# Shared expert of a mixture-of-experts layer: from token tiles against resident weights to blocks of 512 tokens against streamed weight chunks

### Which function is being tuned?

```python
# x = x + MIX*sigmoid(si + sj + b) + (1-MIX)*layernorm(x), then with h = layernorm(x):
router_logits = h @ gate_w.T                               # 16 experts
topk_w, topk_idx = top_k(softmax(router_logits), 4)        # weights normalised to sum 1
shared = silu_mul(h @ shared_gate_up.T, 1408) @ shared_down.T   # hidden width 1408
shared = shared * sigmoid(h @ shared_gate_vec.T)
sparse = sum over the 4 chosen experts of cw * (silu_mul(h @ expert_gate_up.T, 352) @ expert_down.T)
x = x + shared + sparse
```

### What does the change do?

The shared expert gets a stage of its own, and the 16 experts keep the old code. The tokens form four blocks of 512, and the hidden width 1408 forms 11 chunks of 128. For each of the 44 pairs of a block and a chunk (a slot, s), the chunk's weights are loaded from DRAM, split by ScalarE and VectorE, and used as the stationary operand (128x128) of gate and up, past which the block's 512 transposed tokens are moved. The product then has the hidden width on partitions, so it is split and used directly as the stationary operand of down, whose sums over the 11 chunks stay in four PSUM banks, one per token tile of the block. At a block's end VectorE scales the sums, adds the tokens and a plain DMA stores the rows. The router becomes matmuls of its own with the router weights stationary (8 of 512 columns per block) and four small transposes of the logits per block. At the head, the four token tiles of the first block are prepared together, and the norms of the later blocks are spread over the slots. SBUF is laid out by hand so that buffers of both stages share addresses.

```diff
+SI = 1408
...
+BLOCKS = B
+GROUP = TILES // BLOCKS
+BLOCK = S
+SCH = SI // P
+SLOTS = BLOCKS * SCH
+RING = 3
...
-        ps_ht = [bank("ps_ht0"), bank("ps_ht1")]
-        ps_g, ps_u = bank("ps_g"), bank("ps_u")
-        ps_y = [bank("ps_y0"), bank("ps_y1")]
-        ps_at, ps_r = bank("ps_at"), bank("ps_r")
...
+        ps_sy = [bank(f"ps_sy{j}") for j in range(GROUP)]
+        ps_gu = [bank(f"ps_gu{j}") for j in range(3)]
+        ps_tr = bank("ps_tr")
...
+            def load_chunk(s):
+                if s >= RING:
+                    sp.wait_ge(shlo_done, PARTS * (s - RING + 1))
+                c = s % SCH
+                sp.dma_start(sh_stage[:, s % RING, :], sh[c * P:(c + 1) * P, :]).then_inc(sh_in[s % RING], 16)
...
-            def store_ht(t):
-                sp.wait_ge(ht_kept, t + 1)
-                sp.dma_start(ht_dram[t * P:(t + 1) * P, :], ht_ring[:, t % 2, :]).then_inc(ht_out[t % 2], 16)
...
-            def load_ht(s, b):
-                if not isinstance(s, int) or s >= TILES + 2:
-                    sp.wait_ge(htlo_done, s - 1)
-                    alone(sp)
-                sp.dma_start(h_ring[:, b, :], ht_dram[bass.ds(tile_of(s) * P, P), :]).then_inc(h_in[b], 16)
...
+            def store_out(t):
+                sp.wait_ge(out_ready, t + 1)
+                sp.dma_start(out[t * P:(t + 1) * P, :], rows_of(t)).then_inc(out_st[t // GROUP], 16)
...
+            def shared_hi(s):
+                act.wait_ge(sh_in[s % RING], (s // RING + 1) * 16)
+                for part in range(PARTS):
+                    if s >= RING and part == PARTS - 1:
+                        act.wait_ge(down_done, GROUP * (s - RING + 1))
+                    elif s >= RING:
+                        act.wait_ge(up_done, s - RING + 1)
+                    nc.scalar.activation(wsh_part(s, part, 0), sh_stage[:, s % RING, part * H:(part + 1) * H],
+                                         ACT.Copy).then_inc(shhi_done, 1)
...
+            def shared_silu(s):
+                act.wait_ge(gate_done, s + 1)
+                at_least(act, atlo_done, s - 1)
+                nc.scalar.activation(sact[:, s % 2, :], ps_gu[2 * s % 3][:, :], ACT.Silu).then_inc(silu_done, 1)
+            def shared_at_hi(s):
+                act.wait_ge(prod_done, s + 1)
+                at_least(act, down_done, GROUP * (s - 1))
+                nc.scalar.activation(sat[:, s % 2, 0, :], sact[:, s % 2, :], ACT.Copy).then_inc(athi_done, 1)
...
-            def keep_first(s, b):
-                act.wait_ge(down_done, s + 1)
-                act.wait_ge(x1_out[s // GROUP], GROUP * 16)
-                nc.scalar.activation(acc[:, bass.ds(s * H, H)], ps_y[b][:, :], ACT.Copy).then_inc(acc_done, 1)
...
+            def shared_lo(s, parts=range(PARTS)):
+                for part in parts:
+                    dve.wait_ge(shhi_done, PARTS * s + part + 1)
+                    v.tensor_tensor(wsh_part(s, part, 1), sh_stage[:, s % RING, part * H:(part + 1) * H],
+                                    wsh_part(s, part, 0), ALU.subtract).then_inc(shlo_done, 1)
...
+            def shared_product(s):
+                dve.wait_ge(silu_done, s + 1)
+                dve.wait_ge(up_done, s + 1)
+                v.tensor_tensor(sact[:, s % 2, :], sact[:, s % 2, :], ps_gu[(2 * s + 1) % 3][:, :],
+                                ALU.mult).then_inc(prod_done, 1)
+            def shared_at_lo(s):
+                dve.wait_ge(athi_done, s + 1)
+                v.tensor_tensor(sat[:, s % 2, 1, :], sact[:, s % 2, :], sat[:, s % 2, 0, :],
+                                ALU.subtract).then_inc(atlo_done, 1)
...
+            def keep_out(t):
+                dve.wait_ge(down_done, GROUP * ((t // GROUP + 1) * SCH - 1) + t % GROUP + 1)
+                v.scalar_tensor_tensor(out=rows_of(t), in0=ps_sy[t % GROUP][:, :], scalar=sgate[:, t:t + 1],
+                                       in1=rows_of(t), op0=ALU.mult, op1=ALU.add).then_inc(out_ready, 1)
...
-            def accumulate(s, b):
-                dst = acc[:, bass.ds(tile_of(s) * H, H)]
-                dve.wait_ge(down_done, s + 1)
-                dve.wait_ge(acc_done, s)
-                v.tensor_tensor(dst, ps_y[b][:, :], dst, ALU.add).then_inc(acc_done, 1)
-            def accumulate_last(s, b):
-                accumulate(s, b)
-                dst = acc[:, bass.ds(tile_of(s) * H, H)]
-                dve.wait_ge(acc_done, s + 1)
-                v.tensor_scalar(dst, dst, sgate[:, bass.ds(tile_of(s), 1)], None, ALU.mult).then_inc(scaled_acc, 1)
...
+            def router(b):
+                pe.wait_ge(htlo_done, (b + 1) * GROUP)
+                pe.wait_ge(rwlo_done, 1)
                 for k in range(KC):
-                    at = base + (k * GU_ROOM + off)
+                    pe.matmul(ps_tr[:, :], rw_both[:, k, :], sht[:, b % HT_SLOTS, 0, k, :], start=k == 0, stop=False)
+                    ins = pe.matmul(ps_tr[:, :], rw_hi[:, k, :], sht[:, b % HT_SLOTS, 1, k, :], start=False,
+                                    stop=k == KC - 1)
...
+            def transpose_logits(b):
+                pe.wait_ge(lgt_kept, b + 1)
+                for j in range(GROUP):
+                    ins = pe.transpose(ps_tr[:, j * RT_LO * 2:(j + 1) * RT_LO * 2],
+                                       lg_t[0:RT_LO * 2, j * P:(j + 1) * P], ident[0:RT_LO * 2, 0:RT_LO * 2])
+                ins.then_inc(lg_done, 1)
...
+            def gate_or_up(s, part, done):
+                b = s // SCH
+                dst = ps_gu[(2 * s + part) % 3]
+                for k in range(KC):
                     ks = slice(k * P, (k + 1) * P)
-                    ins = three(dst[:, 0:I + more], ht_hi[:, b, ks], ht_lo[:, b, ks],
-                                weights[:, bass.ds(at, I + more)], weights[:, bass.ds(at + UNIT_W, I + more)],
+                    h_hi, h_lo = sht[:, b % HT_SLOTS, 0, k, :], sht[:, b % HT_SLOTS, 1, k, :]
+                    ins = three(dst[:, :], wsh_part(s, part, 0)[:, ks], wsh_part(s, part, 1)[:, ks], h_hi, h_lo,
                                 k == 0, k == KC - 1)
                 ins.then_inc(done, 1)
...
+            def shared_down(s):
+                pe.wait_ge(atlo_done, s + 1)
+                pe.wait_ge(shlo_done, PARTS * (s + 1))
+                b, c = s // SCH, s % SCH
+                for j in range(GROUP):
+                    if c == 0 and b > 0:
+                        pe.wait_ge(out_ready, (b - 1) * GROUP + j + 1)
+                    js = slice(j * P, (j + 1) * P)
+                    ins = three(ps_sy[j][:, :], sat[:, s % 2, 0, js], sat[:, s % 2, 1, js], wsh_part(s, 2, 0),
+                                wsh_part(s, 2, 1), c == 0, c == SCH - 1)
+                    ins.then_inc(down_done, 1)
...
+            for s in range(SLOTS):
+                b = s // SCH
+                if s % SCH == 0:
+                    pe.wait_ge(htlo_done, (b + 1) * GROUP)
+                pe.wait_ge(shlo_done, PARTS * s + 1)
+                at_least(pe, prod_done, s - 1)
+                gate_or_up(s, 0, gate_done)
+                for g, base in BASE.items():
+                    if s == base + 7:
+                        pe.wait_ge(logits_kept, g)
+                        transpose_rows(g * GROUP)
+                    if s == base + 8:
+                        transpose_rows(g * GROUP + 2)
+                pe.wait_ge(shlo_done, PARTS * s + 2)
+                at_least(pe, silu_done, s)
+                gate_or_up(s, 1, up_done)
+                for g, base in BASE.items():
+                    if s == base + 7:
+                        transpose_rows(g * GROUP + 1)
+                    if s == base + 8:
+                        transpose_rows(g * GROUP + 3)
+                for g, first in ROUTER_AT.items():
+                    if s == first:
+                        router(g)
+                    if s == first + 1:
+                        transpose_logits(g)
+                if s == COUNTS_AT:
+                    pe.wait_ge(logits_kept, BLOCKS)
+                    count_tokens()
+                if s > 0:
+                    shared_down(s - 1)
...
-            def add_shared(t):
-                pool.wait_ge(scaled_acc, t + 1)
-                pool.dma_start(out[bass.ds(t * P, P), :], acc[:, bass.ds(t * H, H)],
-                               accum_op=ALU.add).then_inc(shared_out, 16)
```

More of the change, by code:

```diff
@@ L50, with build @@
 GUESS = float(0x5F3759DF)
[L51 to L55, removed]
-SLOT_COLS = SLOT_TILES + 2
[L59 to L65, removed]
+SLOT_COLS = SLOT_TILES + 2
+BASE = {1: 0, 2: 4, 3: 8}
+ROUTER_AT = {0: 0, 1: 9, 2: 13, 3: 17}
+COUNTS_AT = 21
+WALK_AT = 34
+UNIT0_AT = 35
+def build(nc, x, ctx_t, w_ij, bias, gate_t, sh, gu, dn, out):
     h_dram = nc.dram_tensor("h_rows", [TOKENS + P, H], F32, kind="Internal").ap()
-    ht_dram = nc.dram_tensor("h_transposed", [TOKENS, H], F32, kind="Internal").ap()
     slots_dram = nc.dram_tensor("slot_rows", [SLOT_COLS * P, 2], I32, kind="Internal").ap()
@@ L324, in _ @@
```

(279 more changed lines are left out.)

702 lines of the change are left out of this document (276 added, 426 removed).

### What does the profiler show before the change?

One profiled execution on the slowest core, in us unless ns is written; L12 is line 12 of the kernel. 1 busy time (PEld: TensorE's weight loads), 2 busy tenths in 40 slices (PEclk: granted clock), 3 DMA queues, 4 the chain that ended last, 5 costly groups with the idle time before them and its releaser, 6 DMA issues.

```text
span 953.2 us, 21706 instructions
## 1 busy us (share of the span) xinstructions
PE 917.9 (96%) x5296; PEld 848.5 (89%) x5297; DVE 468.7 (49%) x957; ACT 382.7 (40%) x695; POOL 338.7 (36%) x413
## 2 busy tenths in 40 slices
PE   5599999999999999999999999999999999999994
PEld 4589899999999999999999999999999999999993
DVE  6876545556765655444544244443344334444221
ACT  5555455322422233222454345454445444554331
POOL 3321210000007775213344444444444444444442
PEclk9999999999999999999999999999999999999998
DMA  8543242311111154644775576764676566674443
GB/s 327 195 169 115 108 159 60 114 41 44 45 35 44 45 147 125 111 81 87 161 176 121 124 168 168 168 165 85 164 169 164 97 155 173 161 175 77 78 77 45
DMA packets 57535, 117.31 MB, mean 123 GB/s; under 512 B 9440, under 2 KB 9472, under 8 KB 57504
## 3 DMA queue, kind: packets, MB, share of 16 engines
q0 software_dynamic: 20896, 43.24, 25.7%
q1 hardware_dynamic: 35024, 70.57, 22.9%
q10 hardware_dynamic: 1584, 3.15, 0.9%
HBM read 80.60 MB, written 36.33 MB: 123 GB/s over the span
## 4 chain that ended last, share of the span: by engine, by line
PE 92%; DVE 4%; DMA 2%; issue 1%; ACT 1%; SPq 0%; POOL 0%; POOLq 0%; ACTq 0%; DVEq 0%
PE ps_y L960 10%; PE ps_y L961 10%; PE ps_y L962 10%; PE ps_g L960 9%; PE ps_g L962 9%; PE ps_g L961 9%; PE ps_u L960 9%; PE ps_u L961 9%; PE ps_u L962 9%; PE ps_at L990 5%; PE ps_ht L973 4%; DMA acc<-in_x 1%; DVE stats L537 1%; DVE acc L559 1%; DVE rstd L581 1%
## 5 line engine op out<-in xcount | busy, mean ns | idle before, releaser
L615 DVE TENSOR_TENSOR at_lo<-ps_at,at_hi 128x384 fp32r<-128x384 f32 x136 | 75.9, 558 | 344.8 <-ACT at_hi L394 344.2
L960 PE MATMUL ps_u<-weights,ht_hi 128*128 (+1 forms) x544 | 187.4, 344 | 0.0
L960 PE MATMUL ps_g<-weights,ht_hi 128*128 (+2 forms) x544 | 184.8, 340 | 1.4 <-DVE act_buf L621 0.7
L1176 POOL DMA_INDIRECT out_rows<-y_ring,scatter_row x72 | 114.3, 1587 | 200.3 <-ACT y_ring L413 128.2
L961 PE MATMUL ps_g<-weights,ht_hi 128*128 (+2 forms) x544 | 177.3, 326 | 0.0
L962 PE MATMUL ps_g<-weights,ht_lo 128*128 (+2 forms) x544 | 177.2, 326 | 0.0
L961 PE MATMUL ps_u<-weights,ht_hi 128*128 (+1 forms) x544 | 176.1, 324 | 0.0
L962 PE MATMUL ps_u<-weights,ht_lo 128*128 (+1 forms) x544 | 176.0, 323 | 0.0
L960 PE MATMUL ps_y<-weights,at_hi 128*128 (+3 forms) x408 | 162.1, 397 | 2.4 <-DVE at_lo L615 1.9
L961 PE MATMUL ps_y<-weights,at_hi 128*128 (+3 forms) x408 | 161.0, 395 | 0.0
L962 PE MATMUL ps_y<-weights,at_lo 128*128 (+3 forms) x408 | 159.9, 392 | 0.0
(11 more groups left out here) (156 smaller groups left out, 1237.5 us busy)
## 6 DMA issues: line engine op xcount, KB each, us to landing
stage<-in_gu SPq DMA_DIRECT2D x80, 352.0 KB, 4.9
h_ring<-h_transposed SPq DMA_DIRECT2D x48, 256.0 KB, 2.7
stage<-in_dn SPq DMA_DIRECT2D x40, 256.0 KB, 4.3
out_rows<-acc SPq DMA_DIRECT2D x16, 256.0 KB, 2.3
h_rows<-hn_ring SPq DMA_DIRECT2D x16, 256.0 KB, 2.0
h_transposed<-ht_ring SPq DMA_DIRECT2D x16, 256.0 KB, 2.3
out_rows<-acc POOLq DMA_DIRECT2D x16, 256.0 KB, 4.1
stage<-in_dn SPq DMA_DIRECT2D x20, 192.0 KB, 4.3
```

What stands on the lines that cost most here:

```text
L615: v.tensor_tensor(at_lo[:, :], ps_at[:, 0:len(DOWN) * P], at_hi[:, :], ALU.subtract).then_inc(atlo_done, 1)
L960: pe.matmul(dst, lhs_hi, rhs_hi, start=start, stop=False)
L1176: pool.indirect_dma_start(out, bass.IndirectOffsetOnAxis(ap=scatter_row[:, b, 0:1], axis=0), y_ring[:, b, :], None, bounds_check=TOKENS + ...
```

### How long did it take before?

| | |
|---|---|
| time, median of 3 runs | 955.6 us (954.56 to 956.13) |
| span of the profiled execution | 953.2 us, 21706 instructions |
| PE (TensorE matmul) busy | 917.9 us, 96% of the span |
| DVE (VectorE) / ACT (ScalarE) / POOL (GpSimd) busy | 468.7 / 382.7 / 338.7 us |
| the chain of work that ended last | PE 92%, DVE 4%, DMA 2%, issue 1%, ACT 1% |
| first gate matmul of the shared expert | at 34.95 us |
| DMA | 117.31 MB, mean 123 GB/s |
| granted TensorE clock | 9 tenths or more of full speed in every slice but the last |

### Faster or slower?

New time over old: 0.960, so faster.

The changed kernel takes 916.4 us (915.8 to 920.1) against 955.4, a ratio of 0.960 (95% interval 0.959 to 0.961): 39 us faster. Single executions lie at 915.8 to 916.6, with one at 920.1. The profiled execution's span is 914.4 us against 953.2.

The account below looks back on a forecast made before the run. TensorE was taken to set the time: 402 us for 64 shared tiles plus about 1.6 for the router before, against 364 + 7.4 + 1.6 after, 403 - 374, some 30 us less. Expected 925 us, 913 to 939, faster at 0.93.

Parts of the forecast that it names:

- TensorE as the limit, other engines off the path: From 48 to 443 us TensorE is busy 393.4 of 395 us; dropped accumulations, reloads and stores were off the path.
- The transposes of the product: Shared expert, old kernel: three per tile with the refill behind take about 0.35 us; removing them saves 64 x 0.35 = 22 us.
- Fuller chunks and fewer, longer matmuls: Shared expert: the short fourth down chunk (three matmuls on 96 rows, 0.71 us per tile) and some cost per matmul go.
- the balance of 30: Shared expert with router: 403 us before minus 374 after, some 30 us less.
- A matmul of 512 columns: New shared stage: 0.230 us each, 36 per slot 8.28 us, 44 slots 364 us.
- The head: Kernel start: needs four tiles ready instead of one, but x tiles come first and singly; taken as even.
- The old gate and up streams: Old shared tiles: six gate matmuls take 0.96 us, so 24 of 352 columns take 3.84 us per tile.
- The first block's token transposes: The transposes of the tokens were said to stay; no gain was counted for them.
- The experts' part: After the shared expert: all of the experts' work stays; no gain was counted.
- a few us of stalls: New slots: VectorE and ScalarE work, about 3 us, fits in 8.28, routing included, apart from a few us of stalls.
- The feared exposure of the split: Product, copy and subtraction not hidden behind the former chunk's down: 44 x 1.7 = 75 us more, about 1000; slower at 0.05.
- router matmuls and logit transposes: New stage: router matmuls cost 4 x 8 x 0.230 = 7.4 us, logit transposes perhaps 1.6.

### Why was the prediction right?

The main cause of the 39 us is that TensorE, which sets the end in both kernels, has less to do for the shared expert: from its first gate matmul to the handover to the experts the stage went from 415.5 to 384.4 us, with TensorE busy for 99% of either.

**TensorE as the limit, other engines off the path.** This was the basis of the forecast, and it held. With VectorE's 48 sums taken out of the old kernel its busy time fell by 32 us and the time did not move (955.0 against 955.6 us). With 48 matmuls of 512 columns added to the new one it took 12.9 us more. So the dropped sums, though they look large in the diff, are not what was gained. That the reloads of transposed tokens and the accumulating stores, which left with them, are not either is only argued: no run took them out alone.

**The transposes of the product.** The forecast counted 22 us for them, the largest single term, at 0.35 us per tile read from a single tile. With them left out of 62 of the 64 tiles the old kernel took 17.9 us less, 0.29 per tile, in part because in eight tiles the split of the activation then ended later than TensorE.

**Fuller chunks and fewer, longer matmuls.** A chunk of 96 rows costs as much as one of 128 (0.236 and 0.232 us), so a hidden width cut as 4 x (128+128+96) needs 12 passes of down where 1408 = 11 x 128 needs 11. With as many, 48 of 512 columns, added to the new kernel its shared stage took 10.6 us longer and the whole kernel 12.9. Gate and up move exactly as many columns as before, but in 1056 matmuls instead of 1536. Cutting the new streams in half added 1056 matmuls and 12.4 us, 11.8 ns each, so by that price 480 fewer are worth about 5.7 us.

**Where the other 9 us came from.** The forecast said 30 less and 39 came, inside the range. (Its sum for the new stage is 373 us and not 374; the balance of 30 is right.) Five terms gave more than it allowed. A matmul of 512 columns was priced at 0.230 us from a tile of the old kernel; in the new stage it takes 0.2267, and 1584 of them make 5.2 us. The head was taken as even, and the first gate matmul starts 3.7 us earlier (31.25 instead of 34.95 us), even though four tiles instead of one have to be ready. The old gate and up streams were priced at 0.160 us per matmul, and their mean is 0.1615: 2.3 us. The first block's token transposes moved ahead of the stage: 1.8 us. The experts' part was taken as the same and came out some 1.6 us shorter, for a reason left open. Against them stand the transposes' 4 us too many, and waits for VectorE with the lower clock behind them, which the forecast had as "a few us of stalls" outside its sum. About 5 us of these lie at the router's logits; all such losses of the new stage are 3.5 us more than those of the old one. These terms make some 7 of the 9 us, and the other 2 stay open.

**The feared exposure of the split.** The strongest way to lose was that the product, its copy and its subtraction, three operations in a row per chunk, would not be hidden: 75 us. They are hidden, and with more room than the forecast gave them. By the order of the code, a chunk's down comes behind the former chunk's down and the next chunk's gate and up, 8.16 us, and not behind the former down alone (2.72 us). In one slot up issues its last matmul at 212.22 us, the three operations run from 212.72 to 214.80, and the down that needs them starts at 220.61:

```profile
212.72 0.69 DVE L694 TENSOR_TENSOR sact<-sact,ps_gu 128x512 f32<-128x512 f32 x1 [2.84 <-PE ps_gu L1110]
214.11 0.69 DVE L700 TENSOR_TENSOR sat<-sact,sat 128x512 fp32r<-128x512 f32 x1 [0.70 <-ACT sat L435]
220.61 0.39 PE L1108 MATMUL ps_sy<-wsh,sat 128*128 128x512 f32 x1
```

TensorE waits nowhere for the split activation in this stage.

**A sum over the stage.** Transposes -18.5 (17.9 scaled to 64 tiles), down 133.8 - 119.7 = -14.1, gate and up 248.1 - 239.4 = -8.7, router matmuls and logit transposes about +7.7, the first block's token transposes now ahead of the stage -1.8, waits and the lower clock behind them +3.5 against before: -32 us. Measured are -33.5, that is the 31.1 between the marks and 2.4 for the last tile's transposes and down, which the old kernel runs behind its mark.

### What carries over to other kernels?

When the trace shows TensorE full, price a re-tiling by TensorE's instruction stream first: columns moved, matmuls issued, partly filled contraction chunks, and transposes that exist only because a product comes out with the wrong axis on partitions. Choosing which operand is stationary so that the next matmul can use the result without a transpose removes that last term, and a queue that also serves a new small stage (here the router's logits behind norm statistics on VectorE) is where some of the gain is given back. A matmul's price in a stream that changes every few matmuls is not its price in a long even one: 0.230 us, read in the old kernel, became 0.2267 in the new stage, and these 3 ns were worth 5 us. The old kernel's mean of 0.232 would have been further off.

### What did the runs show of the hardware?

Streams of fp32r matmuls, each with its own weight load, start 0.120, 0.160 and 0.2267 us apart at 256, 352 and 512 columns, which is 0.417 ns per column (the 2.4 GHz level) and 13.3 ns on top. The Trainium skill, "TensorE: Matmul & The Clock Gate", section "Wait — 56ns, not 53.3ns?", gives a fixed piece of about 2.5 ns for back-to-back matmuls; these traces show five times that. At the lower clock, after the start and after the wait at 131 us, 512 columns take 0.427 us, which is 512 columns at 1.2 GHz with nothing on top. The Trainium skill gives 426.7 ns for it in the same section, and the trace agrees.

In the old kernel's down and in the experts of both kernels 512 columns take 0.232 us on the mean, with single distances from 0.22 to 0.24, while in the new stage most keep to 0.2267. There too the even pace is lost for a while when the stream changes. Behind four transposes twelve down matmuls take 2.86 us (139.22 to 142.08) instead of 2.72, a single distance of 0.31 and then up to nine from 0.224 to 0.236 before they settle:

```profile
138.87 0.60 PE L1119 MATMUL ps_tr<-ident,hn_ring 128*128 128x128 f32 x4
139.22 0.48 PE L1108 MATMUL ps_sy<-wsh,sat 128*128 128x512 f32 x1
...
142.08 0.39 PE L1108 MATMUL ps_gu<-sht,wsh 128*128 128x512 f32 x1
```

A change of length does it as well. With gate and up cut into streams of 256 columns and down left as it was, the first five of the down matmuls start 0.232 us apart on the mean and the next seven 0.227. In the old kernel a tile has nine down matmuls, and a stream of 352 columns comes before and behind them, so there they may never settle. That this is the whole of the 0.232 is not shown: the old kernel's code differs in other ways too.

The records of weight loads are 0.19 us long at every stream length, yet at 256 columns matmuls start every 0.120 us: loads overlap each other or the matmuls, and the record isn't the pace. The Trainium skill, "TensorE: Matmul & The Clock Gate", section "LDWEIGHTS (loading the stationary operand)", gives a load's time as its columns divided by 1.2 GHz. From it 128 columns are estimated at 107 ns, which the run at 256 columns does not contradict.
